# Statistics of batches 8 to 15 on ScalarE's accumulator, signs at later steps, weight loads in eight parts

### What is the reference?

```python
# x (16, 128, 256), ctx (16, 128, 64); 32 query heads, 8 key/value heads, head size 8
x = x + tanh(g_xattn) * attention(layernorm(x), ctx, ctx)      # softmax over the 128 context rows
h = relu(einsum('bsd,hd->bsh', layernorm(x), sign(up_w)) * up_scale)      # hidden 1024
out = x + tanh(g_ffn) * einsum('bsh,dh->bsd', h, sign(down_w)) * down_scale * output_scale
# layernorm: (x - mean) / sqrt(var + 1e-5) over the last axis, 256 wide
```

### What does the change do?

The statistics of batches 8 to 15 leave VectorE. ScalarE makes them in two passes a batch with its accumulator output: `mean` (an Identity over the 256 values, scaled) and `variance` (a Square with the negative mean as bias), two batches in step 0 and one in each of steps 1 to 6. VectorE keeps one small operation a group (`variances`) and the offsets. The signs move from unit 5 of steps 2 to 9 to unit 4 of steps 6 to 13. The two weight matrices, 1 MB each, are no longer loaded by one transfer each at the start but by four of 256 KB each in steps 0 to 7, and the load of the last token group moves behind the first stacked transfers. In the start, ScalarE's rounding of the context keys (`high_keys`) goes behind the norm of batch 1, and GpSimd's `shift_halves(0, 0)` goes ahead of its work on those keys and no longer waits for the offsets. Near the end of the attention VectorE makes the output factors before the second statistics of batches 8 to 11. `up` waits for the low half of the tokens only ahead of the products that read it. GpSimd, not VectorE, adds the first half of the last outputs. New buffers (NA1, VR1, JK) and semaphores are declared; those lines are left out.

```diff
...
@@ -214,10 +217,16 @@
             load_tokens(1)
             load_context(1)
             load_tokens(2)
-            sp.dma_start(UW[:, :, :], up_w.rearrange("(k p) f -> p k f", p=128)).then_inc(ld_w[0], 16)
-            for n in range(3, NG + 1):
-                load_tokens(n)
-            sp.dma_start(DW[:, :, :], down_w.rearrange("(c p) h -> p c h", p=128)).then_inc(ld_w[1], 16)
+            load_tokens(3)
+
+            def load_up(q):
+                ks = slice(2 * q, 2 * q + 2)
+                sp.dma_start(UW[:, ks, :], up_w.rearrange("(k p) f -> p k f", p=128)[:, ks, :]).then_inc(ld_w[0][q], 16)
+
+            def load_down(q):
+                hs = slice(q % 2 * HID // 2, q % 2 * HID // 2 + HID // 2)
+                sp.dma_start(DW[:, q // 2, hs],
+                             down_w.rearrange("(c p) h -> p c h", p=128)[:, q // 2, hs]).then_inc(ld_w[1][q], 16)
 
             def stacked(b, r):
 
@@ -275,6 +284,7 @@
                 if t == -1:
                     stacked(2, 0)
                     stacked(2, 1)
+                    load_tokens(4)
                 elif has(t, 3):
                     stacked(t + 3, 1)
                 if t == B - 3:
@@ -283,6 +293,10 @@
                     down_signs(1)
                 if t in (0, 2, 3, 4, 5, 6):
                     keys(2 if t == 0 else t + 1)
+                if 0 <= t < 4:
+                    load_up(t)
+                if 4 <= t < 8:
+                    load_down(t - 4)
 
             for n in range(2):
                 for p in range(2):
@@ -292,7 +306,10 @@
                     for p in range(2):
                         tokens(n + 2, p)
                 for h in range(2):
-                    sp.wait_ge(y_ready, 2 * n + h + 1)
+                    if (n, h) == (NG - 1, 0):
+                        sp.wait_ge(y_last, 1)
+                    else:
+                        sp.wait_ge(y_ready, 2 * n + (h if n < NG - 1 else 0) + 1)
                     bs = slice(n * GB + 2 * h, n * GB + 2 * h + 2)
                     sp.dma_start(out[bs, :, :].rearrange("b s f -> s b f"), X[:, bs, :]).then_inc(stored, 16)
             sp.wait_ge(stored, 16 * 2 * NG)
@@ -402,9 +419,8 @@
             nc.gpsimd.memset(va[1][:, :, :, 0:16], 0.0).then_inc(v_ready, 1)
             nc.gpsimd.memset(va[1][:, :, :, 17 + D:32], 0.0).then_inc(v_ready, 1)
             inverse_roots(1)
-            pool.wait_ge(nb_ready, 2)
+            shift_halves(0, 0)
             rest_of_keys()
-            shift_halves(0, 0)
             low_queries(2)
             low_keys()
             shift_halves(0, 1)
@@ -417,8 +433,8 @@
                 if has(t, 4):
                     layer_norm(t + 4, 1 if t + 4 < GB else (t + 4) // GB + 1)
                     high_queries(t + 4)
-                if t in (2, 6):
-                    inverse_roots(3 + t // 6)
+                if t in (3, 7):
+                    inverse_roots(3 + t // 7)
                 if t >= 0 and has(t, 1):
                     shift_halves(t + 1, 1)
                 if t >= B - 2:
@@ -432,6 +448,9 @@
             add_attention(B - 2)
             add_attention(B - 1)
             root_group(3)
+            pool.wait_ge(ys_ready, 2 * NG - 1)
+            bs = slice(B - GB, B - GB + 2)
+            nc.gpsimd.tensor_tensor(X[:, bs, :], X[:, bs, :], YS[:, 0:2, :], ALU.add).then_inc(y_last, 1)
 
 
         @block.scalar
@@ -467,6 +486,20 @@
                 nc.scalar.copy(KP[:, KROWS[1], 0, 0:D],
                                CTX[:, :, :].rearrange("p b (j d) -> p (b j) d", d=D)[:, KROWS[1], :]).then_inc(kb_hi, 1)
 
+            def mean(b):
+
+                act.wait_ge(ld_x[b // GB + 1], 16)
+                if b > 2 * GB:
+                    act.wait_ge(var_ready, b - 2 * GB)
+                nc.scalar.activation(JK[:, :], X[:, b, :], ACT.Identity, scale=-1.0 / (16 * E),
+                                     accum_out=NA1[:, b:b + 1]).then_inc(mean_ready, 1)
+
+            def variance(b):
+
+                act.wait_ge(mean_ready, b - 2 * GB + 1)
+                nc.scalar.activation(JK[:, :], X[:, b, :], ACT.Square, scale=1.0 / 16, bias=NA1[:, b:b + 1],
+                                     accum_out=VR1[:, b:b + 1]).then_inc(var_ready, 1)
+
             def apply_batch(n, i):
 
                 act.wait_ge(nb2_ready, n + 1)
@@ -483,7 +516,7 @@
 
             def sign(n, quarter):
 
-                act.wait_ge(ld_w[n], 16)
+                act.wait_ge(ld_w[n][quarter], 16)
                 w = slice(quarter * HK * E // 4, (quarter + 1) * HK * E // 4)
                 nc.scalar.activation(WS[n][:, w], WF[n][:, w], ACT.Sign).then_inc(sign_done, 1)
 
@@ -543,9 +576,9 @@
             act.wait_ge(qtr_done, 2)
             nc.scalar.copy(QT[0][:, 2:4, :].rearrange("p a n -> p (a n)"),
                            QBANK[1][:, 0:1024]).then_inc(qt_ready[1], 1)
-            high_keys()
             layer_norm(1, 1)
             high_queries(1, slice(0, QH))
+            high_keys()
             layer_norm(2, 1)
             high_queries(2, slice(0, QH))
             middle()
@@ -563,8 +596,16 @@
                     if c == 3 and has(t, -1):
                         act.wait_ge(pv_done, 2 * t)
                         nc.scalar.copy(OS[(t - 1) % 2][:, :], PO[:, :]).then_inc(os_ready, 1)
-                    if 2 <= t <= 9 and c == 5:
-                        sign((t - 2) // 4, (t - 2) % 4)
+                    if t == 0 and c in (1, 5):
+                        mean(2 * GB + c // 4)
+                    if t == 0 and c in (2, 6):
+                        variance(2 * GB + c // 4)
+                    if 1 <= t <= 6 and c == 1:
+                        mean(2 * GB + t + 1)
+                    if 1 <= t <= 6 and c == 6:
+                        variance(2 * GB + t + 1)
+                    if 6 <= t <= 13 and c == 4:
+                        sign((t - 6) // 4, (t - 6) % 4)
 
             hidden(0)
             act.wait_ge(pv_done, 2 * B)
@@ -639,10 +680,20 @@
                 nc.vector.scalar_tensor_tensor(VE1[:, STAT[n]], MV1[:, STAT[n], 1], EPS, MV1[:, STAT[n], 1], ALU.add,
                                                ALU.max).then_inc(ve_ready, 1)
 
+            def variances(n):
+
+                dve.wait_ge(var_ready, (n - 2) * GB)
+                nc.vector.scalar_tensor_tensor(VE1[:, STAT[n]], VR1[:, STAT[n]], EPS, VR1[:, STAT[n]], ALU.add,
+                                               ALU.max).then_inc(ve_ready, 1)
+
             def offsets(n):
 
                 r = STAT[n]
                 dve.wait_ge(rs_ready, n + 1)
+                if n > 2:
+                    nc.vector.scalar_tensor_tensor(NB1[:, r], NA1[:, r], 16.0, RS1[:, r], ALU.mult,
+                                                   ALU.mult).then_inc(nb_ready, 1)
+                    return
                 nc.vector.scalar_tensor_tensor(NB1[:, r], MV1[:, r, 0], -1.0, RS1[:, r], ALU.mult,
                                                ALU.mult).then_inc(nb_ready, 1)
 
@@ -815,11 +866,9 @@
                         norm_batch(1)
                     if c == 5 and t >= 0 and has(t, 1):
                         shift_out(t + 1, 0)
-                    if t in (0, 1, 3, 4, 5, 6) and c in ((2, 6) if t < 2 else (0,)):
-                        statistics(2 * GB + (2 * t + c // 6 if t < 2 else t + 1), 3 if t < 2 else 4)
-                    if (t, c) in ((2, 0), (6, 2)):
-                        aggregates(3 + t // 6)
-                    if (t, c) in ((3, 4), (7, 4)):
+                    if (t, c) in ((3, 0), (7, 0)):
+                        variances(3 + t // 7)
+                    if (t, c) in ((3, 7), (7, 7)):
                         offsets(3 + t // 7)
                     if t == B - 2 and c == 6:
                         norm_batch(2)
@@ -842,11 +891,11 @@
                                 norm_batch(b)
                             aggregate_group(1)
                         if c == 5:
+                            largest_everywhere()
+                            output_factors()
                             for b in range(2 * GB, 3 * GB):
                                 norm_batch(b)
                             aggregate_group(2)
-                            largest_everywhere()
-                            output_factors()
                             offsets_group(1)
                             for i in range(GB):
                                 apply_batch(1, i)
@@ -883,7 +932,7 @@
                     low_group(3)
             for h in range(2):
                 outputs(NG - 1, h)
-                add_outputs(NG - 1, h)
+            add_outputs(NG - 1, 1)
 
 
         @block.tensor
@@ -989,9 +1038,6 @@
             def up(g):
 
                 n, k = g // HK, g % HK
-                if k == 0:
-                    for p in range(2):
-                        pe.wait_ge(xt_ld[p], 16 * (n + 1))
                 if g == 0 or g == 4:
                     pe.wait_ge(ut_ld[g // 4], 16)
                 if g < 2:
@@ -1003,6 +1049,8 @@
```

(2 more changed lines are left out.)

### What does the profiler show before the change?

How to read it: one execution, slowest core, us unless ns; L and a number is a source line. 1 busy time by engine, 2 the same in 40 slices (tenths; PEclk the granted TensorE clock), 3 DMA queues, 4 the chain that set the end, 5 groups by cost and what they waited for, 6 DMA issues and landing times.

```text
span 191.2 us, 4210 instructions
## 1 busy us (share of the span) xinstructions
PE 163.0 (85%) x1457; PEld 91.4 (48%) x1459; DVE 161.2 (84%) x364; ACT 138.5 (72%) x245; POOL 98.7 (52%) x204
## 2 busy tenths in 40 slices
PE   3888688897988996989889897879999799999980
PEld 3735334443443443445534432226665566566560
DVE  7899997999999998999999999999397847537544
ACT  1869246786997887888787878665986877677640
POOL 4359988888879898889894325328002000000000
PEclk9999958999999999999999999999999999999999
DMA  3999937349767667375373863503250332300303
GB/s 109 217 345 350 112 70 148 68 93 137 138 117 121 132 132 98 74 101 108 68 111 76 98 115 58 111 3 59 51 95 18 110 69 45 108 0 10 105 0 110
DMA packets 59061, 19.55 MB, mean 102 GB/s; under 512 B 53536, under 2 KB 58784, under 8 KB 59040
## 3 DMA queue, kind: packets, MB, share of 16 engines
q1 hardware_dynamic: 57280, 19.01, 49.9%
q10 hardware_dynamic: 1760, 0.27, 1.0%
HBM read 4.86 MB, written 2.10 MB: 36 GB/s over the span
## 4 chain that ended last, share of the span: by engine, by line
PE 31%; DVE 27%; issue 11%; DMA 9%; ACT 8%; POOL 7%; SPq 4%; POOLq 1%; ACTq 0%; DVEq 0%
DVE NM L743 9%; PE PO L967 8%; DMA CTX<-in_ctx 5%; PE PT L954 5%; ACT P L561 4%; PE PT L1024 4%; DMA QT<-MT 4%; PE PSA L1007 3%; DVE X L738 3%; DVE HP L724 3%; DVE YS L730 3%; PE PSB L1024 2%; PE PX L975 2%; DVE ST L680 2%; ACT OS L565 2%
## 5 line engine op out<-in xcount | busy, mean ns | idle before, releaser
L561 ACT ACTIVATE P<-PT 128x512 f32<-128x512 f32 x128 | 69.8, 596 | 20.7 <-PE PT L954 19.5
L954 PE MATMUL PT<-QT,KTA 64*128 64x512 f16 x128 | 42.8, 393 | 10.3 <-ACT P L561 6.1
L743 DVE TENSOR_REDUCE NM<-PSA 128x4 f32<-128x512 f32 x64 | 42.9, 671 | 0.0
L743 DVE TENSOR_REDUCE NM<-PSB 128x4 f32<-128x512 f32 x64 | 40.7, 669 | 0.2 <-PE PSB L940 0.2
L724 DVE TENSOR_TENSOR HP<-HF,HP 128x512 f16<-128x512 f32 x32 | 22.4, 706 | 17.9 <-ACT HP L533 17.9
L967 PE MATMUL PO<-P,VA 128*32 128x512 f32 x256 | 35.0, 618 | 2.2 <-ACT OS L565 2.2
L954 PEld LDWEIGHTS PT<-QT,KTA 64*128 64x128 bf16 x128 | 11.9, 95 | 37.1 <-ACT P L561 16.2
L940 PE MATMUL PSA<-KTA,QT 64*128 64x128 bf16 x256 | 25.4, 223 | 1.1 <-DVE NM L743 1.1
L940 PE MATMUL PSB<-KTA,QT 64*128 64x128 bf16 x256 | 25.3, 222 | 0.3 <-DVE NM L743 0.3
L320 POOL TENSOR_TENSOR QS<-Q,QS 128x768 f16<-128x768 f32 x14 | 23.0, 1641 | 0.1
L1024 PE MATMUL PT<-DT,HP 128*128 128x256 f16 x128 | 16.5, 273 | 1.8 <-DVE HP L724 1.6
(11 more groups left out here) (109 smaller groups left out, 254.4 us busy)
## 6 DMA issues: line engine op xcount, KB each, us to landing
out<-X SPq DMA_DIRECT2D x8, 256.0 KB, 2.1
X<-in_x SPq DMA_DIRECT2D x3, 512.0 KB, 10.5
UW<-in_L_ffn_up_weight SPq DMA_DIRECT2D x1, 1024.0 KB, 10.9
DW<-in_L_ffn_down_weight SPq DMA_DIRECT2D x1, 1024.0 KB, 9.8
QT<-MT SPq DMA_DIRECT2D x32, 8.0 KB
QT<-QS SPq DMA_TRANSPOSE x28, 3.2
X<-in_x SPq DMA_DIRECT2D x1, 384.0 KB, 4.7
CTX<-in_ctx SPq DMA_DIRECT2D x1, 384.0 KB, 9.5
```

The lines of the kernel that those rows point to most:

```text
L561: nc.scalar.activation(P[t % 2][:, c, :], PT_[c % 2][:, :], ACT.Exp, scale=SCALE).then_inc(exp_done, 1)
L743: nc.vector.tensor_reduce(NM[b % 2][:, c // 4, c % 2, c // 2 % 2, :], PSU[u % 4].rearrange("p (g t) -> p g t", g=G), AX.X, ALU.max, negate ...
L954: nc.tensor.matmul(PT_[c % 2][:, :], KTA[rows, b, c // 2 * 128:c // 2 * 128 + 128], QT[b % 4][rows, c // 2, :], start=True, stop=True).the ...
```

### How long did it take before?

| what | before |
|---|---|
| time, median of 3 | 193.25 us (192.8 to 193.4) |
| the profiled execution's own time | 192.99 us |
| its span | 191.2 us |
| busy PE / VectorE (DVE) / ScalarE (ACT) / GpSimd (POOL) | 163.0 / 161.2 / 138.5 / 98.7 us |
| granted clock, mean | 0.98 |
| DMA, mean over the span | 102 GB/s |

### What happened to the run time?

New time over old: 1.0366, so slower.

The changed kernel took 201.39 us (median of four runs, 198.96 to 202.13) where the kernel before took 193.32 us beside it: a ratio of 1.0366, 95% interval 1.0256 to 1.0476. The change makes the kernel slower by about 3.7%. Its profiled execution took 201.68 us with a span of 199.9 us.

A forecast was written before the change was run, and what follows sets the result against it. VectorE was taken to bound attention steps 1 to 7, with a TensorE-ScalarE loop of 5.96 us beneath. Gains of 2.4 + 0.8 + 0.7 + 0.3 = 4.2 us gave 189.0 us, range 186.3 to 191.8 us.

The forecast's parts named there:

- the price of the loads: Weight loads spread over steps 0 to 7: given no cost in the sum, only a danger of delaying the maxima's small transfers.
- the rival: Steps 1 to 7: 0.9 us passes and loads delaying small transfers make steps 6.9 us, total 194.9 us; chance of slower 0.08.
- VectorE sets the pace of steps 1 to 7: Attention steps 1 to 7: VectorE busy 14.59 of 15.00 us; removing statistics gives at most 3.5 us, 2.4 us counted.
- the loop of 5.96 us: Attention steps after VectorE's statistics end: TensorE and ScalarE hand each other work in a closed loop, 5.96 us a step.
- ScalarE pays 1.2 us a step: Attention steps: two plain passes of 0.60 us a batch, with the sign gone, put ScalarE near 5.8 us a step.
- The start gains 0.8 us: Start: the context keys' 0.84 us leaves the path to the first exponentials, counted as 0.8 us.
- The end gains 0.69 us: End: the last outputs' second half no longer waits for the first half's addition, 0.69 us, counted as 0.7 us.
- Earlier factors and the later wait, 0.3 us: Earlier output factors and the later wait in the feed-forward part: put together at a 0.3 us gain.
- its pass of 0.9 us: ScalarE, in the slower case: an accumulating pass costs 0.9 us instead of 0.6 us.

### Why was the prediction wrong?

The prediction was 189.0 us, faster by 4.2 us; measured were 201.39 us, slower by 3.7% (2.6 to 4.8%). The main cause is that the weight loads, spread over steps 0 to 7, stand in SyncE's queue ahead of the 8 KB transfers that bring the maxima back to TensorE, and that TensorE waits for these: with the loads put back at the start the kernel took 1.010 (1.005 to 1.015) of the time of before instead of 1.037, and with the loads spread and only the signs moved with them in the kernel before it took 1.015 (1.007 to 1.024). The second cause is ScalarE's passes, by where they stand: with the loads at the start and the statistics on VectorE again the ratio is 1.002 (0.998 to 1.006). The step of the prediction that failed first is the price of the loads, which its sum put at nothing; they cost 3.6 of the 5.7 us that the steps 1 to 7 lost.

- The weight loads cost nothing on the way. That was not argued at all; I saw 0.77 of DMA busy time and put the danger into the rival, with a chance of 0.08. In step 3 of the kernel before with the loads spread, a load added 0.58 us of issue, and the small transfer behind it took 4.52 us instead of 3.66. In the changed kernel the one behind a load in step 3 took 4.29 us, and 1.69 us with the loads at the start. The loads cost time in three of the seven steps alone, 3, 5 and 7, in which the small transfer also met a 16 KB transfer on the instruction queue. The kernel before already waited for that transfer twice on its chain, 3.66 us in step 3 and, as the line below shows, 3.47 us at step 7, which was the sign that nothing could be put ahead of it for free.

```profile
69.50 3.47 DMA QT<-MT
```

- VectorE sets the pace of steps 1 to 7, so relieving it gives up to 3.5 us. VectorE was the busiest engine, and it was relieved: 13.06 instead of 14.59 us of 15. But the steps grew from 6.46 to 7.29 us on average. Two things failed here. I took the loop of 5.96 us that follows in later steps as the only other limit, and this loop was free of new transfers and new passes: even with the loads at the start and the variance at a better place, the seven steps took 44.9 us, against 45.3 before and 41.7 in that loop. And the average of 6.46 us hid that the steps before were unequal: step 4, with one of VectorE's statistics in it, already took 5.96 us, and 2.3 of the hoped-for 3.5 us lay in steps 3 and 7 (7.24 and 7.03 us), where the chain waits for the small transfer.
- ScalarE pays 1.2 us a step and stays just under the loop. The price was about right, 1.30 us measured with the two accumulator reads. The conclusion was wrong: a busy share below one does not make a pass free, since its place decides. At unit 6 the pass sits between two exponentials that TensorE waits for in turn; moving it to unit 3, with the same work, took the seven steps from 47.4 to 44.9 us. VectorE's wait for the variances, 1.2 us in each of two steps, was not foreseen either.
- The start gains 0.8 us. ScalarE's copy of the sums in step 1 started 1.4 us later, not earlier. With the old order put back it stood at 35.5 us against 35.2 us with the new one, but in a profile in which ScalarE was late from 3.25 us on for another reason. So the gain is not seen, and what part of the 1.4 us belongs to the change stays open.
- The end gains 0.69 us. From the first scaled output to the last addition it took 2.74 us before (185.88 to 188.62 us) and 2.58 us after (194.48 to 197.06 us): 0.16 us. GpSimd's addition and VectorE's ran at the same time, and VectorE's took 1.26 us instead of 0.69 us.
- Earlier factors and the later wait, 0.3 us: nothing that can be measured; a kernel that keeps them, without the loads and the passes, took 1.002 (0.998 to 1.006) of the time of before.
- The granted clock was left out. Behind step 13 the changed kernel lost 1.5 us, in a stretch in which the clock was at its lower level for some 7 us. TensorE had been busy 2.96 of the 4 us just ahead of it; in the kernel before 3.01 of 4 us (126 to 130 us) were followed by no such fall. The stretch goes with the loss: in the eight profiles the rest of the span behind step 13 is 84.1 to 84.7 us in the three that have such a stretch between step 13 and the last 4 us, and 82.6 to 83.1 us in the five that have none. But it comes and goes between kernels with the same passes and loads, so it is not shown that the change brings it.
- The rival of the prediction named the loads, beside a dearer pass, as what could hold up the small transfers. That mechanism was right; its pass of 0.9 us was not (0.61 and 0.69 us with the reads), and its size was too small: 6.9 us a step and 194.9 us, against 7.29 us and 201.39 us. It also counted on 1.5 us gained at the two ends, where 2.9 us were lost.

### What carries over to other kernels?

Before a load is moved from an idle start into a busy loop, look at what shares its queue there: here 8 KB on the critical path took up to 4.5 us behind a load of 256 KB and beside a transfer of instructions, against 1.7 us where it met neither. Look at the steps one by one, too, since an average hides the two or three in which the chain waits for something else. Work given to an engine that is not the busiest is only free in a gap of that engine, so find the gap in the timeline and put it there, not just anywhere in the step. A rival that the rows already hint at, such as a small transfer that the chain waits for, deserves a price in the sum and not only a sentence.

### What did the runs show of the hardware?

An accumulating pass of ScalarE is two instructions: 0.41 to 0.50 us for 256 values, and a read of 0.19 to 0.20 us behind it.

Transfers of 16 KB on the queue that the profile calls "instruction", 10 to 15 us apart in steps 1 to 12, go with slow small transfers. In the eight profiles together, 23 of the 8 KB transfers issued after 25 us took over 3 us, and each of them overlapped one; the 185 that met none took 2.8 us at most. That the one slows the other is argued from this, as no run moved the instruction transfers alone.

VectorE and GpSimd can hold each other up. The timeline of the end of the changed kernel:

```profile
195.25 1.26 POOL L453 TENSOR_TENSOR X<-X,YS 128x512 f32<-128x512 f32 x1 [41.40 <-DVE YS L781]
195.80 1.26 DVE L789 TENSOR_TENSOR X<-X,YS 128x512 f32<-128x512 f32 x1
```

VectorE's addition, 0.69 us without a neighbour, lasts 1.26 us, ends 0.55 us after GpSimd's, and so seems to have begun its own work only near GpSimd's end. In the kernel with the variance at unit 3, an operation of 0.17 us lasted 1.46 us beside one of GpSimd and ended with it. The Trainium skill, page "SBUF — State Buffer", section "Who interferes with whom", says that a VectorE instruction with two inputs in SBUF contends with a GpSimd instruction that reads SBUF. Both cases agree: each of the two VectorE instructions has two inputs in SBUF, and each was longer, by 0.57 and by 1.29 us.
